# The first image rows in eight transfers, waited for in two steps

## The diff under test

Each of the four transfers of twelve image rows becomes two of six rows, with a semaphore of its own. Each queue issues the early six rows of both partition halves first, then the late six rows. SyncE issues the rows 0 to 5 and 6 to 11, ScalarE the rows 12 to 17 and 18 to 23. The early transfers have the semaphores 0 to 3, the late ones 4 to 7. The first product's first step waits for the early four, its second step for the late four. SyncE issues the mixing weights once its third transfer has landed (the late rows of the first partition half); before, it was its first. Five idle matmuls stand ahead of the first product instead of seven.

```diff
-        xh_loaded = [sem(f"xh_loaded{i}") for i in range(2 * OCTS)]
+        xh_loaded = [sem(f"xh_loaded{i}") for i in range(4 * OCTS)]
...
         def load_rows(eng, i):
 
-            for o in range(OCTS):
-                src = t["x"][o, 12 * i:12 * i + 12, :].rearrange("r (h w) -> h r w", w=HW)
-                dst = xh[64 * o:64 * o + 64, 768 * i:768 * i + 768].rearrange("p (r w) -> p r w", w=HW)
-                eng.dma_start(dst, src).then_inc(xh_loaded[2 * i + o], 16)
+            for k in range(2):
+                for o in range(OCTS):
+                    r0 = 12 * i + 6 * k
+                    src = t["x"][o, r0:r0 + 6, :].rearrange("r (h w) -> h r w", w=HW)
+                    dst = xh[64 * o:64 * o + 64, 64 * r0:64 * r0 + 384].rearrange("p (r w) -> p r w", w=HW)
+                    eng.dma_start(dst, src).then_inc(xh_loaded[4 * k + 2 * i + o], 16)
...
-            sp.wait_ge(xh_loaded[0], 16)
+            sp.wait_ge(xh_loaded[4], 16)
...
-            for b in (0, 2, 3, 1, 0, 2, 3):
+            for b in (0, 2, 3, 1, 0):
                 mm(bank(b), idle[:, 0:128], idle, start=True, stop=True)
...
                 pe.wait_ge(head_loaded, 16)
-                for rows in xh_loaded:
-                    pe.wait_ge(rows, 16)
                 for k in range(2):
+                    for rows in xh_loaded[4 * k:4 * k + 4]:
+                        pe.wait_ge(rows, 16)
                     for n in range(6):
```

## The computation

```
def _spectral_conv(x, w):
    B, Cin, H, W = x.shape
    x_ft = jnp.fft.rfft2(x, norm='ortho')
    out = jnp.einsum('bixy,ioxy->boxy', x_ft[:, :, :M1, :M2], w.astype(x_ft.dtype))
    out_ft = jnp.zeros((B, w.shape[1], H, W // 2 + 1), dtype=x_ft.dtype)
    out_ft = out_ft.at[:, :, :M1, :M2].set(out)
    return jnp.fft.irfft2(out_ft, s=(H, W), norm='ortho')
...
x = coords @ fc0_w + fc0_b
x = jnp.transpose(x, (0, 3, 1, 2))
for sw, cw, cb in ((sw0, cw0, cb0), (sw1, cw1, cb1), (sw2, cw2, cb2), (sw3, cw3, cb3)):
    x1 = _spectral_conv(x, sw)
```

## The kernel as it stood

| what | value |
|---|---|
| median of three runs | 453.42 us (452.5 to 453.87) |
| the profiled execution's own time | 455.65 us |
| its span on the slowest core, core 2 | 453.8 us |
| spans of the eight cores | 444.7 to 453.8 us |
| TensorE matmuls busy | 415.0 us, 91% |
| GpSimd busy | 224.3 us, 49% |
| share of the chain that ended last, TensorE | 70% |
| share of the same chain, idle matmuls (line 901) | 2% |

### Profiler output for the unedited kernel

One profiled execution on the slowest core, in us unless ns is written; L12 is line 12 of the kernel. 1 busy time (PEld: TensorE's weight loads), 2 busy tenths in 40 slices (PEclk: granted clock), 3 DMA queues, 4 the chain that ended last, 5 costly groups with the idle time before them and its releaser, 6 DMA issues.

```text
span 453.8 us, 20280 instructions; the slowest of 8 cores (444.7 to 453.8 us)
## 1 busy us (share of the span) xinstructions
PE 415.0 (91%) x9435; PEld 299.1 (66%) x9435; DVE 250.1 (55%) x439; ACT 199.4 (44%) x296; POOL 224.3 (49%) x163
## 2 busy tenths in 40 slices
PE   7998999999999999998999999977997888999891
PEld 3674888999558889983788899545882111445461
DVE  3555586637467737474578437463540002774677
ACT  1630545751024478110345860012458887616531
POOL 3891798884819897673598975000040000240030
PEclk9998999999999999999999999998999999999997
DMA  8725000030240001204200010252000000000000
GB/s 160 193 71 168 8 5 5 10 90 3 74 132 6 4 10 31 63 4 132 78 4 4 9 34 3 51 166 105 5 4 1 2 1 1 0 0 1 1 1 23
DMA packets 10500, 18.89 MB, mean 42 GB/s; under 512 B 4488, under 2 KB 6064, under 8 KB 10288
## 3 DMA queue, kind: packets, MB, share of 16 engines
q1 hardware_dynamic: 7984, 16.22, 12.1%
q10 hardware_dynamic: 2240, 1.34, 1.3%
q0 software_dynamic: 192, 0.03, 0.2%
HBM read 10.78 MB, written 0.26 MB: 24 GB/s over the span
## 4 chain that ended last, share of the span: by engine, by line
PE 70%; DVE 14%; ACT 5%; DMA 4%; issue 4%; SPq 3%; ACTq 0%; DVEq 0%
PE ps L1084 15%; PE ps L985 9%; PE ps L1003 9%; PE ps L1069 8%; PE ps L1054 8%; PE ps L1035 5%; ACT arena L1210 4%; DMA modes<-modes 4%; PE ps L1138 4%; SPq L387 3%; PE ps L1064 3%; DVE arena L1226 3%; PE ps L901 2%; PE ps L453 2%; PE ps L952 1%
## 5 line engine op out<-in xcount | busy, mean ns | idle before, releaser
L1203 ACT ACTIVATE arena<-ps,arena 128x1024 f32<-128x1024 f32 x64 | 71.2, 1116 | 125.6 <-PE ps L1084 125.6
L318 POOL TENSOR_TENSOR modes<-arena 128x512 f32<-128x512 f32 (+1 forms) x78 | 104.0, 1373 | 41.6 <-ACT arena L1203 41.4
L1293 DVE STREAM_TRANSPOSE arena<-ps 128x512 f32<-128x512 f32 x128 | 83.7, 695 | 69.4 <-PE ps L1054 58.3
L1084 PEld LDWEIGHTS ps<-arena 64*64 64x64 f32 x4096 | 86.0, 135 | 28.5 <-issue 17.1
L1084 PE MATMUL ps<-arena 64*64 64x64 f32 x4096 | 81.3, 221 | 6.4 <-issue 4.1
L1054 PE MATMUL ps<-modes,arena 40*64 40x320 f32 x512 | 58.3, 447 | 6.2 <-DMA modes<-modes 6.2
L1226 DVE STREAM_TRANSPOSE arena<-modes 128x1024 f32<-128x1024 f32 x42 | 49.0, 1210 | 24.0 <-PE ps L985 22.3
L1069 PE MATMUL ps<-arena 64*64 64x512 f32 x384 | 58.4, 601 | 0.0
L985 PE MATMUL ps<-arena 128*64 128x80 f32 x1536 | 55.3, 233 | 1.8 <-issue 1.0
L985 PEld LDWEIGHTS ps<-arena 128*64 128x64 f32 x1536 | 54.0, 138 | 2.9 <-DVE arena L1226 1.4
L1184 ACT ACTIVATE modes<-ps 128x320 f32<-128x320 f32 x96 | 45.9, 485 | 9.2 <-PE ps L985 3.4
(11 more groups left out here) (166 smaller groups left out, 482.7 us busy)
## 6 DMA issues: line engine op xcount, KB each, us to landing
modes<-modes SPq DMA_DIRECT2D x56, 100.0 KB
arena<-sw SPq DMA_DIRECT2D x7, 640.0 KB, 5.3
arena<-tail_w SPq DMA_DIRECT2D x1, 1804.5 KB, 10.3
arena<-sw SPq DMA_DIRECT2D x4, 320.0 KB, 4.0
modes<-modes ACTq DMA_DIRECT2D x8, 100.0 KB
arena<-x SPq DMA_DIRECT2D x16, 48.0 KB
modes<-sw SPq DMA_DIRECT2D x1, 640.0 KB, 9.3
arena<-x ACTq DMA_DIRECT2D x2, 192.0 KB, 6.0
```

What stands on the lines that cost most here:

```text
L318: nc.gpsimd.tensor_tensor(fold_buffer(u, q).rearrange("p (h w) -> p h w", w=32)[:, rows], src[:, 0, rows], src[:, 1, rows], ALU.subtract i ...
L1084: m = mm(bank(OUT_PAIRS[n % 3] + i)[cols, 64 * h:64 * h + 64], z_row(n // 4, a ^ i, z0)[q], back_w[q, q], start=False, stop=h == 7)
L1203: nc.scalar.activation(dst, src, ACT.Gelu, bias=cb if l else cb_raw[:, 0:1]).then_inc(x_ready, 2)
L1293: nc.vector.transpose(z_place(half, jh, jl, oh), bank(z_banks(n)[jh])).then_inc(z_sb, 1)
```

## Expected

TensorE was taken to set the pace, but to wait in the head; of 1.8 us gained there, 1.5 us of GpSimd slack less its 1.1 us delay left about 0.4 us, giving 453.0 us, range 451.5 to 454.1.

## On the chip

The edit hardly moved the run time (+0.43%).

The changed kernel is slower. Its median is 455.47 us beside 453.55 us for the kernel before (20 runs of each), and the ratio is 1.0043 with a 95% interval of 1.0027 to 1.0058: about 1.9 us more. The intervals are taken without runs in which one half of the chip was disturbed.

What follows compares the result with a forecast made beforehand.

Steps and rivals of the forecast that it cites:

- no change for the likeliest result: Whole kernel: a time within 0.3% of the kernel before, chance 0.72; faster by over 0.3% had 0.21, slower 0.07.
- the first product ends 1.8 us earlier: Head, TensorE: the first step runs while late rows travel, so the first product ends near 10.95 and not 12.73.
- GpSimd takes most of it back: Layer 0 mixing: weights issued at 8.3 instead of 7.22, GpSimd ends about 1.1 us later, at 27.8, against 1.5 slack.
- The 0.4 us that were to be left: Mixing's third part: gain that arrives, 1.5 us of slack less GpSimd's 1.1 us delay, about 0.4 us.
- The removed idle matmuls cost and bring nothing: Head, TensorE: two idle matmuls fewer change nothing, since the idle matmuls end at 7.5.
- Behind the mixing everything shifts with it: After the mixing: all later work moves earlier by the gain that arrives, about 0.4 us.
- The strongest way to slower: Mixing: weights 2.5 us or more later, GpSimd past 29, mixing a microsecond later, 454.5 us; slower by over 0.3%, chance 0.07.

## Looking back

### Why the prediction was wrong

The prediction said 453.0 us and held no change for the likeliest result; the kernel takes 1.9 us more than before. The main cause: without two idle matmuls ahead of it, TensorE's code for layer 0, the first spectral layer, stands 6 records earlier (a record is one instruction of TensorE in the trace), the DMA packet with the next block of code comes too late, and TensorE stands still for 1.4 to 3.3 us near 45 us, in all eight cores. The kernel before with five idle matmuls, and nothing else of the change, took 455.7 us (ratio 1.0052); the changed kernel with two matmuls of two columns put in their place took 452.9 us (0.9996).

Point by point:

- *TensorE waits in the head for image rows; with the split, the first product ends 1.8 us earlier, at 10.95 us.* Right: it ended at 10.99 on core 2, 1.7 us earlier; in the mean of the cores 1.1 us earlier, because on other cores the first product had started sooner in the kernel before (9.4 to 10.3 us beside 10.85), on three of them right behind the idle matmuls, with no wait for rows.
- *GpSimd takes most of it back, since the weights' issue moves to 8.3 us; its last spread ends 1.1 us later.* Right in its mechanism: the issue came at 8.89 us and the last spread ended 1.25 us later, at 27.92, and the mixing waited for it. The 0.4 us that were to be left are not shown. On core 2, from whose times the sum was made, the mixing ended at 29.58 us beside 29.56. In the mean of the cores it ended 0.4 us earlier, but that agreement may be luck: among four kernels with the old transfers, which differ only in their idle matmuls, the same mean lies anywhere from 29.0 to 29.6 us, and among four with the new ones from 28.9 to 29.2.
- *The removed idle matmuls cost and bring nothing, since they end at 7.5 us.* This is the step that failed. As to the time it was off as well: at five the idle matmuls ended between 7.6 and 9.1 us, since TensorE's rate doubles only 4.6 to 7.7 us into the span (on core 2 their weight loads follow each other every 0.85 us up to 7.60 and about every half of that afterwards; the trace has no record of the granted clock before that moment, and 1.00 from it on). That part costs nothing that shows: the kernel before with two of its seven idle matmuls cut to two columns took 453.65 us (ratio 0.9995, 0.9974 to 1.0016). What costs is that their eight records of code are gone.
- *Behind the mixing everything shifts with it.* Wrong for the same reason: the two executions' half microsecond ahead at the first GELU (ScalarE's activation that ends the layer's first part) was 1.3 us behind at the end of the layer.
- *The strongest way to slower: the weights so late that the mixing ends a microsecond later.* It wasn't what happened; with the new transfers, the later gate and all seven idle matmuls the kernel took 453.32 us (0.9985, 0.9959 to 1.0011).

The stall is the larger part of the loss, but not all of it. In the mean of the cores the four kernels traced with the stall end layer 0 at 79.6 us and the four without it at 77.0, 2.6 us apart, and the gap itself makes up 1.9 us of that (2.35 beside 0.43). In some cores the granted clock falls behind it. Busy time of each engine by stretch, with the granted clock, for core 6 of the kernel before with six idle matmuls, whose gap is the second longest (3.4 us):

```profile
44.00:47.00 3.00, 0.81 (x53) 0.73 (x46) 1.28 (x2) 1.05 (x1) 0.00 (x0) 1.00 0.19 75
47.00:50.50 3.50, 2.53 (x23) 1.82 (x26) 0.94 (x2) 1.11 (x1) 0.64 (x1) 0.56 0.02 5
50.50:54.00 3.50, 3.50 (x80) 2.99 (x76) 0.37 (x1) 0.94 (x1) 3.50 (x4) 0.50 0.00 0
```

TensorE is busy for 0.81 of 3 us, and the next 7 us are granted at half clock (1.2 GHz). In the profiles of the four kernels with the stall, 18 of 32 cores have a stretch at half clock that begins between 44 and 51 us; in those of the four without it, one of 32, and that core has a gap of 2.1 us.

The Trainium skill, in "Runtime: NRT & Kernel Launch", section "Instruction fetch mechanics", says that an engine's code is refilled in 16 KiB blocks of 256 instructions, by a DMA queue that the sequencer drives itself while it executes the current one. The traces agree with the block: 16,384 bytes a packet, 257 records to each. It calls the cost of crossing a block "mostly hidden"; here one and the same crossing is nearly hidden in the kernel before (gap of 0.3 us in the mean) and costs 2.2 us with the code 6 records away.

What stays open: a trace shows when a code packet starts, not when it is asked for. What the late packet does is measured: in every core of the eight kernels traced that stood over 1 us, TensorE went on 1.3 to 1.6 us after the packet's end. That the request falls behind a wait is inferred: in four kernels TensorE waits for VectorE behind its record 940 or 942, and the packet is early; in four others, with fewer instructions ahead, it waits behind 932 to 936, and the packet is late. The late packet starts 2.3 to 4.3 us after the end of the wait, the early one 0.2 to 2.4 us after it. If the early one is asked for ahead of the wait, the wait's own 0.7 to 1.1 us come on top of its time, so the two are not counted from the same point. What a fetch takes, and why it differs so from core to core, is not settled: the 640 KB of the next layer's weights are on their way at that moment (0.68 MB moved on core 4 of the changed kernel between 41 and 44 us), and a kernel without that transfer was not tried.

### What to carry to other kernels

Adding or removing even one instruction on an engine moves all its later code against the blocks in which code is fetched. Where a dense run of small instructions follows a wait (here 128 records in about 1.1 us), look in the trace for a gap called "issue" in the middle of equal instructions with a packet of kind "instruction" that ends a little before the gap does (here 1.3 to 1.6 us); if all cores have it behind the same record, put two narrow instructions early in the program and measure again before the change is judged. When a change touches several things, run each alone: this one's transfers were harmless (453.32 us), and its seemingly free line was the whole loss (455.7 us by itself).

### What the runs showed of the hardware that was not expected

- TensorE can starve for code at full clock in straight code, with no branch there: up to 3.4 us behind one record, resuming 1.3 to 1.6 us after the end of the packet with the code, in every core with a gap of over a microsecond. The granted clock was 1.00 when each of these gaps began.
- The cost does not grow with the shift of the code: 4 records less cost as much as 8 (455.73 and 455.7 us).
- A gap of 2 to 3 us was often followed by a stretch of 3.4 or 6.8 us at half clock, in 18 of the 32 cores of the four kernels with the stall. Such a stretch adds to the loss of its core.
- The start of the idle matmuls at 1.46 us was the same in all cores, but the rise of TensorE's rate came anywhere from 4.6 to 7.7 us in the changed kernel, where each trace's first record of the granted clock (1.00) begins, so that its ten matmul records of idle work took 6.1 to 7.6 us.
